# Experts of a four-layer transformer block on one core: VectorE multiplies Gelu and up before it splits the next weights

## The chip, the cores and the metric

The kernel runs on one core of a Trainium2 chip. Its time is the device time of one execution in microseconds; less is better. Each execution runs the whole program once, from the first load to the last store of the output.

## The reference, cut to what matters

Four blocks follow one another, each `x = layernorm(x + block(x))`: an attention in three parts, eight experts with a router, an attention with a memory, and the block that matters here, 16 experts that choose their tokens. It has 4096 tokens (the leading shape of its own set-up is overridden by the activations), 256 features and 1024 inner features:

```python
logits = flat_x @ gate_w.T
scores = softmax(logits).T                    # 16 experts x tokens
topk_weight, topk_idx = top_k(scores, C)      # C = 512 tokens for each expert
xg = flat_x[topk_idx]
g = einsum('ecd,eid->eci', xg, Wg)
u = einsum('ecd,eid->eci', xg, Wu)
h = gelu(g, approximate=False) * u
eo = einsum('eci,edi->ecd', h, Wd) * topk_weight[..., None]
out = zeros_like(flat_x).at[topk_idx].add(eo) + shared_expert(flat_x)
```

## The kernel before

The whole program is one function per stage, one after another. The change lies in `chosen_experts`, the last stage but one; `final_norm` follows it and reads what it adds up in HBM.

**Numbers in two parts.** Each factor of a matrix product is split into a high part in `fp32r` and the rest of it, also `fp32r`, and a product is made of three matmuls: high x high, high x low, low x high. ScalarE makes the high part by a copy (L3615), VectorE the low part by a subtraction of the high part from the whole (L3654, one helper `rest` for all of them). So there are `w_high` and `w_low` for gate and up weights, `wd_high` and `wd_low` for down weights, `x_high` and `x_low` for tokens, `h_high` and `h_low` for the product of Gelu and up.

**Work of one expert.** An expert j (0 or 1 in a pair, two sets of buffers) has 8 tiles of 128 inner features. For a tile f, TensorE makes gate ("g", six matmuls of 512 columns, L3590) and up ("u", six more). ScalarE takes Gelu of gate out of PSUM (L3634). VectorE multiplies Gelu by up, which it reads from PSUM, into `product` (step ("u", j, f), L3670). ScalarE copies `product` to `h_high`, VectorE subtracts it to `h_low`. When all 8 tiles are there, the down projection ("d") runs over 4 tiles of 128 tokens, 24 matmuls of 256 columns each (L3602), and VectorE multiplies each by the tokens' weights into `y` (L3681). GpSimd scatters `y` into the sum in HBM by an indirect DMA with addition (L3549), waits until the four scatters have landed, copies the next indices (L3539) and gathers the tokens of a later expert (L3542). TensorE transposes these (L3576, eight small matmuls) ahead of the next expert's tile 0.

**The order.** It is written out by hand as a list of spots, one order for each engine:

```python
for j in range(2):
    spots += [(j, f) for f in range(1, FT - 2)] + [("turns", 1 - j), (j, FT - 2), (j, FT - 1), (1 - j, 0), ("down", j)]
```

So expert j runs tiles 1 to 5, the transposes for the other expert, tiles 6 and 7, then tile 0 of the other expert, and then its own down projection. The body of the loop is a pair of experts; the loop runs 7 times, with a part of it laid ahead and the last pair written out after it. Each engine executes its own list strictly in order. Semaphores count the steps of a list, so that a wait for a step means that every step ahead of it in that list is done. Weights are split two spots ahead (`AHEAD = 2`, four buffers). Gate and up have two PSUM banks each, so TensorE may be up to two spots ahead of Gelu (gate) and of `product` (up).

For a spot ScalarE's list is Gelu, `w_high` of the tile two spots on, `wd_high`, `h_high`. VectorE's is `w_low` of the tile two spots on, `product`, `wd_low`, `h_low`. Tile 0 has no down weights to split; tile 1 splits two tiles of them. SP loads the gate and up weights of an expert when VectorE has made the last `w_low` (tile 7) of the expert that held the buffer, and the down weights after its last `wd_low`.

Of the kernel before, what the change touches and what calls it, by code (L numbers as in the profile page):

```python
# [3405 lines left out]
def chosen_experts(nc, io, scr):  # L3406
# [5 lines left out]
    WSLOTS, AHEAD = 4, 2  # L3412
    with ExitStack() as ctx:
# [4 lines left out]
        w_high, w_low = ([st.sb(f"{n}{k}", [P, 2, KD, P], F32R) for k in range(WSLOTS)] for n in ("w_high", "w_low"))  # L3418
        wd_high, wd_low = (st.sb(n, [P, FT, D], F32R) for n in ("wd_high", "wd_low"))
# [6 lines left out]
        h_high, h_low = (two(n, [P, FT, CAP], F32R) for n in ("h_high", "h_low"))  # L3426
# [7 lines left out]
        after = lambda j, f, n: ((number(j, f) + n) % (2 * FT) // FT, (number(j, f) + n) % FT)  # L3434
# [14 lines left out]
        pe_names, act_names, dve_names = [], [], []  # L3449
        for spot in spots:  # L3450
            if spot[0] == "turns":
                x = [(spot[1], m) for m in range(KD)]
                pe_names += [("turn", *n) for n in x]
                act_names += [("turn", *n) for n in x]
                dve_names += [("x_low", *n) for n in x]
            elif spot[0] == "down":
                pe_names += [("d", spot[1], a) for a in range(CT)]
                dve_names += [("y", spot[1], a) for a in range(CT)]
            else:
                pe_names += [("g", *spot), ("u", *spot)]  # L3460
                act_names += [("g", *spot), ahead_of(spot)] + [("wd", *spot)] * (spot[1] > 0) + [("h", *spot)]
                dve_names += [("w_low", *after(*spot, AHEAD)), ("u", *spot)] + [("wd_low", *spot)] * (spot[1] > 0) + [("h_low", *spot)]
        mm, act_s, dve_s = st.steps("mm", pe_names), st.steps("act", act_names), st.steps("dve", dve_names)
        FIRST = {(x, 0, m) for x in ("turn", "x_low") for m in range(KD)} | {(x, 0, f) for x in ("w", "w_low") for f in range(AHEAD + 1)}
        FIRST |= {(x, 0, 0) for x in ("g", "u", "h", "h_low")}
# [368 lines left out]
def build(nc, io):  # L3834
# [43 lines left out]
    with ExitStack() as kept:  # L3878
        hold_for_experts(nc, kept, scr)
        with ExitStack() as held:  # L3880
            scr["x3_turned"] = held.enter_context(nc.sbuf_tensor("x3_turned", [P, KD, N], F32))
            chunk_attention(nc, io, scr)
            shared_expert_and_choice(nc, io, scr)
        chosen_experts(nc, io, scr)
# [34 lines left out]
```

## Time and profile before

| | |
|---|---|
| median of three timed runs | 3719.9 us (3712.08, 3719.9, 3720.89) |
| the profiled execution | 3722.59 us, its span 3720.8 us |
| mean granted TensorE clock | 0.946 |
| TensorE, VectorE, ScalarE, GpSimd busy | 89%, 67%, 45%, 42% of the span |
| the experts' stage | first transposes at 3093.4 us, last `y` starts at 3681.5 us |
| `product`, `h_low` | 128 each, 680 and 693 ns |

A row of stretches holds, in this order: the stretch, its length, then for TensorE's matmuls, TensorE's weight loads, VectorE, ScalarE and GpSimd the busy us and the number of instructions, then the granted TensorE clock (1 is full speed), the share of time in which DMA engines were busy, and GB/s. A row of a timeline holds the start, the length (both us), the engine, the line of the code, the operation, output <- inputs, shapes, the number of merged instructions, and in brackets how long the engine was idle just before it and who ended that. PE is TensorE, DVE is VectorE, ACT is ScalarE, POOL is GpSimd, SPq is SP's queue. Matmuls are pipelined: one lasts 0.39 us in the record and the next starts 0.23 us after it, so the idle time in brackets counts from the recorded end.

### The profile page before, as it was taken

The page shows a single profiled execution, that of the slowest core. Times are in us where ns is not written, and L with a number is a line of the kernel's source. Part 1 is how long each engine was busy: PE and PEld are TensorE (multiplying, and loading weights), DVE is VectorE, ACT ScalarE, POOL GpSimd, SP SyncE. Part 2 cuts the span into 40 slices and gives each one's busy share as a digit, 9 for nine tenths or more (in the row PEclk, how much of TensorE's full clock was granted, in tenths as well). Part 3 has the DMA queues.
Part 4 walks back from the last instruction along what each step waited for, and adds up shares of the span by engine and source line. Part 5 has one row for each costly group of instructions (what it writes and reads, how often), then busy time and mean ns, then how long its engine had stood idle before and what let it go on. Part 6 is the DMA issues. An engine that isn't in the chain of part 4 may idle for free. (4 is left out here: it accounts for less than half of the span.)

```text
span 3720.8 us, 59887 instructions
## 1 busy us (share of the span) xinstructions
PE 3322.3 (89%) x20946; PEld 1853.6 (50%) x21026; DVE 2474.7 (67%) x4221; ACT 1680.8 (45%) x2668; POOL 1562.4 (42%) x1396
## 2 busy tenths in 40 slices
PE   8989999999999998999869956868788997999995
PEld 3322222222455454554545546634465476888884
DVE  3679999996666426666542267977786844565664
ACT  2247777776444433444213345511464213444444
POOL 3232222222788704888426604144563332323231
PEclk9989999999999999999969977889899998999997
DMA  8832322222012072111432241354553113443433
GB/s 207 226 114 70 77 72 66 66 66 71 26 46 84 13 237 80 51 46 53 140 102 86 86 157 54 141 144 110 150 171 107 46 35 119 107 128 102 127 100 102
DMA packets 314146, 370.69 MB, mean 100 GB/s; under 512 B 56434, under 2 KB 244868, under 8 KB 312900
## 3 DMA queue, kind: packets, MB, share of 16 engines
q1 hardware_dynamic: 268436, 304.79, 26.1%
q0 software_dynamic: 34592, 54.08, 7.3%
q10 hardware_dynamic: 10896, 8.92, 0.8%
q8 instruction: 132, 2.16, 0.2%
q14 instruction: 90, 0.74, 0.1%
HBM read 227.76 MB, written 127.27 MB: 95 GB/s over the span
## 5 line engine op out<-in xcount | busy, mean ns | idle before, releaser
L719 DVE TENSOR_REDUCE heads_mx<-modulated_ring 128x1 f32<-128x512 f32 x976 | 628.0, 683 | 36.8 <-PE modulated_ring L636 30.9
L709 ACT ACTIVATE modulated_probs<-modulated_scores 128x1024 f32<-128x1024 f32 x512 | 496.1, 1021 | 143.8 <-PE modulated_scores L657 143.7
L1183 POOL TENSOR_TENSOR causal_total<-causal_total,causal_probs 128x1024 f32<-128x1024 f32 x96 | 229.6, 2392 | 53.0 <-ACT causal_probs L1090 44.7
L1183 POOL TENSOR_TENSOR meta_total<-meta_total,meta_probs 128x1024 f32<-128x1024 f32 x96 | 229.6, 2392 | 52.8 <-ACT meta_probs L1090 44.5
L3549 POOL DMA_INDIRECT scratch_acc<-expert_y,expert_idx x64 | 100.7, 1573 | 358.0 <-DVE expert_y L3681 337.0
L1112 DVE TENSOR_REDUCE meta_mx<-meta_maxima 128x2 f32<-128x1024 f32 x120 | 146.8, 1223 | 108.6 <-PE meta_maxima L975 108.6
L1112 DVE TENSOR_REDUCE causal_mx<-causal_maxima 128x2 f32<-128x1024 f32 x120 | 146.8, 1223 | 108.0 <-PE causal_maxima L975 108.0
L3590 PE MATMUL expert_bank<-expert_x_high,expert_w_high 128*128 128x512 f32 x512 | 202.2, 395 | 3.7 <-DVEq L65 2.2
L3590 PE MATMUL expert_bank<-expert_x_low,expert_w_high 128*128 128x512 f32 x512 | 200.6, 392 | 0.0
L3590 PE MATMUL expert_bank<-expert_x_high,expert_w_low 128*128 128x512 f32 x512 | 200.4, 391 | 0.0
L1090 ACT ACTIVATE causal_probs<-causal_scores 128x1024 f32<-128x1024 f32 x128 | 125.3, 1024 | 140.2 <-PE causal_scores L1003 134.1
L1090 ACT ACTIVATE meta_probs<-meta_scores 128x1024 f32<-128x1024 f32 x128 | 125.3, 1024 | 138.1 <-PE meta_scores L1003 133.2
L666 PE MATMUL modulated_acc<-modulated_probs,modulated_v 128*32 128x512 f32 x1280 | 170.5, 605 | 0.0
L3602 PE MATMUL expert_bank<-expert_wd_high,expert_h_high 128*128 128x256 f32 x512 | 147.2, 288 | 17.3 <-DVE expert_h_low L3654 15.0
L657 PE MATMUL modulated_scores<-modulated_q,modulated_k 128*128 128x512 bf16 x590 | 158.2, 382 | 4.7 <-issue 3.2
L3634 ACT ACTIVATE expert_gelu<-expert_bank 128x512 f32<-128x512 f32 x128 | 74.9, 585 | 170.9 <-PE expert_bank L3590 170.6
L3602 PE MATMUL expert_bank<-expert_wd_low,expert_h_high 128*128 128x256 f32 x512 | 145.7, 285 | 0.0
L3602 PE MATMUL expert_bank<-expert_wd_high,expert_h_low 128*128 128x256 f32 x512 | 145.7, 285 | 0.0
L1673 PE MATMUL top_ups<-top_wgu,top_xT 128*128 x284 | 142.3, 624 | 1.7 <-ACT top_xT L1721 1.7
L3615 ACT ACTIVATE expert_h_high<-expert_product 128x512 fp32r<-128x512 f32 x128 | 80.9, 632 | 135.9 <-DVE expert_product L3670 135.9
L636 PEld LDWEIGHTS modulated_ring<-modulated_k,modulated_q 64*128 64x128 bf16 x640 | 31.2, 93 | 215.5 <-DVE heads_mx L719 186.9
L636 PE MATMUL modulated_ring<-modulated_k,modulated_q 64*128 64x512 bf16 x640 | 127.3, 390 | 10.2 <-DMA modulated_v<-scratch_v 7.0
(591 smaller groups left out, 8211.2 us busy)
## 6 DMA issues: line engine op xcount, KB each, us to landing
scratch_v<-proj_v SPq DMA_DIRECT2D x8, 1024.0 KB, 6.6
ahead_ctx<-scratch_ctx SPq DMA_DIRECT2D x16, 512.0 KB, 5.5
scratch_M<-steps_snap SPq DMA_DIRECT2D x16, 512.0 KB, 3.1
chunk_raw_v<-scratch_v SPq DMA_DIRECT2D x64, 128.0 KB, 2.8
chunk_mem<-scratch_M SPq DMA_DIRECT2D x32, 256.0 KB, 3.0
first_wgu<-x_WgT SPq DMA_DIRECT2D x8, 1024.0 KB, 4.9
first_wgu<-x_WuT SPq DMA_DIRECT2D x8, 1024.0 KB, 7.0
first_wd<-x_WdT SPq DMA_DIRECT2D x8, 1024.0 KB, 5.6
```

The source lines that it names most:

```text
L636: nc.tensor.matmul(ring[bank_of["max", 4 * m + j]][:], qs[s][first(j), place(j), t * P:(t + 1) * P], ks[s][first(j), place(j), keys * CH:( ...
L657: last = nc.tensor.matmul(sc[i][:, x, :], ks[s][:, o, t * P:(t + 1) * P], qs[s][:, o, half * CH:(half + 1) * CH], start=True, stop=True)
L666: last = nc.tensor.matmul(acc[32 * j:32 * j + 32, :], vs[g % SLOTS][:, t, j, :], probs[u % NPROBS][j // 2][:, j % 2, :], start=(t == 0), s ...
L709: nc.scalar.activation(probs[u % NPROBS][i][:], sc[i][:], ACT.Exp, scale=SCALE).then_inc(s_exp, 1)
L719: V.tensor_reduce(mx[h % 2][:, x // 2, 1 - j % 2, j // 2, x % 2:x % 2 + 1], ring[bank_of["max", 4 * m + j]][:], AX.X, ALU.max).then_inc(s_ ...
L1090: nc.scalar.activation(probs[u % NPROBS][:], sc[u % 2][:], ACT.Exp, scale=SCALE).then_inc(s_exp, 1)
L1112: V.tensor_reduce(mx[g % 2][:, x // 2, :, x % 2], maxima_at(m)[:], AX.X, ALU.max).then_inc(s_red, 1)
L1183: G.tensor_tensor(total[g % 2][:], total[g % 2][:], probs[u % NPROBS][:], ALU.add).then_inc(s_add, 1)
L1673: last = nc.tensor.matmul(ups[i % 2][:], xT[i % 2][:, kd, :], wgu[:, kd, bass.ds(e, 1), :].rearrange("p e n -> p (e n)"), start=(kd == 0), ...
L3549: added[j].done(G.indirect_dma_start(out=scr["acc"], out_offset=bass.IndirectOffsetOnAxis(ap=idx[j][a][:], axis=0), in_=y[j][:, a, :], in_ ...
L3590: last = nc.tensor.matmul(bank[2 * of + m % 2][:], w[:, of, kd, :], x[:, kd, :], start=(kd == 0 and n == 0), stop=(kd == KD - 1 and n == 2))
L3602: last = nc.tensor.matmul(bank[4 + m % 2][:, 0:D], h[:, f, toks], w[:, f, :], start=(f == 0 and n == 0), stop=(f == FT - 1 and n == 2))
```

## The change

VectorE's list for a spot gets another order. `product` comes first, and `w_low` of the tile two spots on comes second; `wd_low` and `h_low` stay third and fourth. The lists of the other engines, the waits in front of each step, the buffers and the number of instructions stay. What waits for `w_low` or for `product` waits for another count of the same semaphore. The same list serves the part ahead of the loop, the loop and the part after it.

```diff
             else:
                 pe_names += [("g", *spot), ("u", *spot)]
                 act_names += [("g", *spot), ahead_of(spot)] + [("wd", *spot)] * (spot[1] > 0) + [("h", *spot)]
-                dve_names += [("w_low", *after(*spot, AHEAD)), ("u", *spot)] + [("wd_low", *spot)] * (spot[1] > 0) + [("h_low", *spot)]
+                dve_names += [("u", *spot), ("w_low", *after(*spot, AHEAD))] + [("wd_low", *spot)] * (spot[1] > 0) + [("h_low", *spot)]
```

## Rows read from the trace of the kernel before

**Rows 1.** Busy time by stretch, 100 us of the experts' stage (columns under the table above).
```profile
3300.00:3400.00 100.00, 96.02 (x564) 84.14 (x563) 58.49 (x101) 43.75 (x87) 30.02 (x32) 1.00 0.45 121
```

**Rows 2.** TensorE's waits, 3125 to 3655 us: total, times, longest.
```profile
PE expert_bank L3602 <- DVE expert_h_low L3654: 15.0, 15, 1.7
...
PE expert_bank L3576 <- DMA expert_xg<-scratch_x,expert_idx: 5.4, 12, 0.7
...
PE expert_bank L3576 <- DVE expert_h_low L3654: 1.4, 2, 0.7
```

**Rows 3.** Timeline of VectorE, one spot: start, length, operation.
```profile
3329.68 0.69 DVE L3654 TENSOR_TENSOR expert_w_low<-first_wgu,expert_w_high 128x512 fp32r<-128x512 f32 x1 [0.31 <-ACT expert_w_high L3615]
3330.29 0.68 DVE L3670 TENSOR_TENSOR expert_product<-expert_gelu,expert_bank 128x512 f32<-128x512 f32 x1
3330.89 0.42 DVE L3654 TENSOR_TENSOR expert_wd_low<-first_wd,expert_wd_high 128x256 fp32r<-128x256 f32 x1
3331.67 0.69 DVE L3654 TENSOR_TENSOR expert_h_low<-expert_product,expert_h_high 128x512 fp32r<-128x512 f32 x1 [0.36 <-ACT expert_h_high L3615]
```

**Rows 4.** Timeline of ScalarE, the same spot.
```profile
3328.55 0.58 ACT L3634 ACTIVATE expert_gelu<-expert_bank 128x512 f32<-128x512 f32 x1
3329.03 0.62 ACT L3615 ACTIVATE expert_w_high<-first_wgu 128x512 fp32r<-128x512 f32 x1
3329.55 0.41 ACT L3615 ACTIVATE expert_wd_high<-first_wd 128x256 fp32r<-128x256 f32 x1
3331.01 0.63 ACT L3615 ACTIVATE expert_h_high<-expert_product 128x512 fp32r<-128x512 f32 x1 [1.05 <-DVE expert_product L3670]
3331.54 0.58 ACT L3634 ACTIVATE expert_gelu<-expert_bank 128x512 f32<-128x512 f32 x1
```

**Rows 5.** Timeline of TensorE, a spot and the start of down.
```profile
3305.09 0.39 PE L3590 MATMUL expert_bank<-expert_x_high,expert_w_low 128*128 128x512 f32 x1
...
3307.81 0.39 PE L3590 MATMUL expert_bank<-expert_x_high,expert_w_low 128*128 128x512 f32 x1
3309.27 0.38 PE L3602 MATMUL expert_bank<-expert_wd_high,expert_h_high 128*128 128x256 f32 x1 [1.08 <-DVE expert_h_low L3654]
3309.49 0.28 PE L3602 MATMUL expert_bank<-expert_wd_low,expert_h_high 128*128 128x256 f32 x1
3309.61 0.28 PE L3602 MATMUL expert_bank<-expert_wd_high,expert_h_low 128*128 128x256 f32 x1
```

**Rows 6.** Timeline of TensorE and VectorE, the stage's last spot.
```profile
3665.51 0.39 PE L3590 MATMUL expert_bank<-expert_x_high,expert_w_low 128*128 128x512 f32 x1
...
3666.10 0.69 DVE L3670 TENSOR_TENSOR expert_product<-expert_gelu,expert_bank 128x512 f32<-128x512 f32 x1 [0.26 <-PEq L65]
```

**Rows 7.** Timeline of VectorE, the last `h_low` ahead of down.
```profile
3308.45 0.69 DVE L3654 TENSOR_TENSOR expert_h_low<-expert_product,expert_h_high 128x512 fp32r<-128x512 f32 x1 [0.36 <-ACT expert_h_high L3615]
```

**Rows 8.** Issue of a weights load on SP's queue; the page's landing time.
```profile
3336.64 0.37 SPq L3518 DMA_DIRECT2D first_wgu<-x_WgT  x1
...
first_wgu<-x_WuT SPq DMA_DIRECT2D x8, 1024.0 KB, 7.0
```

**Rows 9.** Timeline of GpSimd and TensorE, from a scatter to the transposes.
```profile
3322.45 1.55 POOL L3549 DMA_INDIRECT scratch_acc<-expert_y,expert_idx  x1 [1.32 <-DVE expert_y L3681]
3326.96 0.83 POOL L3539 COPY expert_idx<-chosen_rows 128x1 int32 x4 [2.96 <-PE expert_bank L3590]
...
3332.43 0.96 POOL L3542 DMA_INDIRECT expert_xg<-scratch_x,expert_idx  x1 [0.30 <-issue]
...
3335.32 1.09 PE L3576 MATMUL expert_bank<-expert_ident,expert_xg 128*128 128x128 f32 x8 [0.65 <-DMA expert_xg<-scratch_x,expert_idx]
```

**Rows 10.** GpSimd beside an idle VectorE; all gathers: shortest, median, longest ns.
```profile
3090.90 0.55 POOL L3539 COPY expert_idx<-chosen_rows 128x1 int32 x4
...
3095.70 0.95 POOL L3542 DMA_INDIRECT expert_xg<-scratch_x,expert_idx  x1 [0.30 <-issue]
...
L3542 POOL DMA_INDIRECT expert_xg<-scratch_x,expert_idx x64: 944/985/1407, 3086.0 to 3620.7; - x64
```

## The prediction

> **What bounds the kernel now.** I read the stretches by engine first. In the stage of the chosen experts TensorE is busy for 96 of 100 us at a granted clock of 1.00, VectorE for 58 and ScalarE for 44 [rows 1]. So in this stage only an idle stretch of TensorE is worth anything. Next I read TensorE's waits between 3125 and 3655 us: 15.0 us in 15 waits ahead of the down projection, one per expert, all for `h_low`, and 6.8 us in 14 waits ahead of the transposes [rows 2]. There is none ahead of gate or up. The second kind is put down to the gather in 12 cases and to a `h_low` long done in 2.
>
> Why is `h_low` late, if VectorE is 42% idle? The order of instructions shows it. A spot is gate and up of one tile of 128 features. On VectorE `w_low` starts at 3329.68, `product` at 3330.29, `wd_low` at 3330.89, `h_low` at 3331.67 [rows 3]; on ScalarE two Gelus start at 3328.55 and 3331.54, with `w_high` at 3329.03, `wd_high` at 3329.55 and `h_high` at 3331.01 between them [rows 4]. From start to start that is a closed ring: Gelu to `w_high` 0.48, to `w_low` 0.65, to `product` 0.61, to `h_high` 0.72, to the next Gelu 0.53, together 2.99 us. `product` stands behind `w_low`, which needs `w_high`, which stands behind Gelu; and the next Gelu stands behind `h_high`, which needs `product`. TensorE needs 3307.81 - 3305.09 = 2.72 us for the twelve matmuls of a spot [rows 5]. The ring loses 0.27 us per spot, and no bank wait shows because the lag stays under the two-bank slack. It shows at the down projection, which needs the last `h_low`. TensorE starts its last up matmul at 3307.81 and the first down matmul at 3309.27 [rows 5], where the spacing inside a group is 0.23.
>
> **The change, part by part.** No instruction is added, removed or resized. In each of 128 spots `product` and `w_low` change places on VectorE; the lists of TensorE and ScalarE stay.
>
> Take s as the start of the last up matmul of tile (j,7). The new chain is:
> - `product` waits for that matmul. The one place where it does so now, without `w_low` ahead of it, is the last spot: 3665.51 to 3666.10, 0.59 us [rows 6]. So `product` starts at s+0.59.
> - `w_low` follows 0.61 later, the start spacing of two such operations [rows 3], and `wd_low` at +0.61 again. Their inputs are there: gate is six matmuls, 1.36 us, ahead of up, so Gelu starts near s+0.59-1.36 = s-0.77, `w_high` 0.48 and `wd_high` 1.00 after that [rows 4].
> - `wd_low` takes 0.42; operations overlap by 0.08 (0.69 long, next start 0.61 later), so `h_low` can start 0.34 after `wd_low`, at s+0.59+0.61+0.61+0.34 = s+2.15. `h_high` isn't late: `product`+0.72, and `h_low` +0.66 after it [rows 3, 4], is s+1.97.
> - From the start of `h_low` to the first down matmul is 3309.27 - 3308.45 = 0.82 [rows 5, 7]: s+2.97.
>
> TensorE itself is there after the next expert's tile 0 (2.72) and one spacing (0.23): s+2.95. So the stall falls to about 0.02. Per spot VectorE needs 0.60+0.61+0.34+0.60 = 2.15 and ScalarE 0.48+0.52+0.33+0.53 = 1.86, both under 2.72, so both follow TensorE and what they lose at the transposes (two `x_low` of `h_low`'s kind, 1.2 to 1.4) is made good before tile 7: TensorE's own stop there, plus 0.57 of slack in each of two spots.
>
> What it is worth: a wait in the list is idle time after an end, and 0.39 (one matmul's length) less 0.23 (the spacing) belongs to the same loss. 15 x (1.00 + 0.16) = **17.4 us**. After a stall the second down matmul also comes 0.22 after the first and not 0.12 [rows 5]; since `h_low` will land just in time I leave this 15 x 0.10 = 1.5 out, as an upper bound. The sixteenth expert's down has no tile beneath it; its chain (0.59, `h_high`, `h_low`) stays, and so do the head and the tail of the stage.
>
> What now waits: `product` waits for TensorE and `w_low` is behind it. It starts at s+1.20 and could be used by TensorE at s+2.02; the gate that reads it, two spots on, starts at s+2.95. The cover is 0.93 us; beyond it each spot would pay the excess. Also behind it are SP's loads: the next-but-one expert's gate and up weights are issued when tile 7's `w_low` is done, at 3336.64 now [rows 8], later by some 0.6 relative to TensorE. They land in 7.0 us [rows 8] and are read nine spots later, 9 x 2.72 = 24 us at least. Nothing. The issues of the down weights follow `wd_low` and move as little.
>
> The gather is where a gain could go. POOL's scatter after the last down tile (3322.45), four index copies (3326.96) and four gathers (the last 3332.43, 0.96 long) lead to the transposes at 3335.32, ahead of which TensorE is idle for 0.65 [rows 9]. This chain starts from `y`, behind the down projection, so all of it moves with TensorE; removing a stall ahead of down doesn't lengthen the wait. What may change is POOL's own pace: copies and gathers take 6.43 us here, but 5.75 (3090.90 to 3096.65) when VectorE is nearly idle [rows 9, 10]. VectorE's density rises by 2.99/2.72, 10%. I add 10% of the 0.68 difference, 0.07 x 14 = **1.0 us** lost. Bounds: all contention gone, 0.68 x 14 = 9.5 gained; every gather at the longest of the 64, 1.407 against a median of 0.985, 4 x 0.42 = 1.69 per expert, 23.6 lost [rows 10].
>
> The Trainium skill bears on this place (SBUF — State Buffer, "SBUF: two separate sides"): a VectorE operation with two SBUF inputs and a GpSimd operation that reads SBUF exclude each other, the later one blocking fully. `w_low`, `wd_low` and `h_low` are of that kind, `product` reads PSUM and isn't. The trace agrees as far as it goes: copies and gathers are longer beside a busy VectorE [rows 9, 10]. By the rule, the block of three that the new order makes could hold POOL longer than 10%; the sum would then be that of the second and third rival below, and not the 1.0 us.
>
> Sum: 17.4 - 1.0 = 16.4 us. The profiled execution took 3722.6 (span 3720.8 and 1.8 around it) and would take 3706.2; the median of the three timed runs is 2.7 lower, 3719.9, so I predict **3703.5 us**. The final normalisation starts 16.4 earlier and keeps its length.
>
> **Rivals.**
> - *A part of the stall stays.* If VectorE's operations followed each other by their full lengths (0.68, 0.69, 0.42) after the wait, `h_low` would start 0.23 later, and 15 x 0.25 = 3.8 us stay: 3707. For it: the margin of my sum is -0.02, so every small error counts in full. Against it: starts 0.61 apart in all rows with work queued.
> - *The gathers take it.* The block of three two-input operations falls on the gather chain, and each chain grows by half of the bound, 0.84 us: 11.8 us lost, 3714. For it: the contention is there now; against it: VectorE's work per expert is the same.
> - *Slower, by the same place.* If every chain grew by over 17.4/14 = 1.24 us the kernel would be slower; at the full bound of 1.69 the loss is 23.6 and the time 3726. Against it: with VectorE 58% busy the median gather takes 0.985 against a shortest of 0.944 [rows 10]. This is where the port rule of the Trainium skill (SBUF — State Buffer, "SBUF: two separate sides") leads if every gather meets a two-input operation.
> - *`w_low` starves gate.* The excess over 0.93 us times 112 spots; one tenth of excess is 11 us. VectorE's queue behind `product` would have to be late by more than a whole operation, for which no row speaks.
> - *The gathers are relieved.* With VectorE now in step with TensorE its idle 0.57 per spot lies in one piece; half of the 9.5 us is gained: 3698.
> - *No effect.* The ring would have to be closed elsewhere. ScalarE's sum of 1.86 leaves no place for that.
>
> **How the numbers follow.** Forecast (3699 to 3706) 0.66; part of the stall stays (to 3710) 0.12; gathers take a part (3708 to 3716) 0.10; gathers take all 0.02; `w_low` starves gate 0.02; no effect 0.01; relieved (3692 to 3699) 0.07. The three runs of before lie 9 us apart, so each bound is moved by some us. Range 3696 to 3711. What can be told from no change is 0.3%, 11 us, so faster means under 3708.7: 0.66 + 0.07 + most of 0.12 = 0.83; within 0.13; slower 0.04.
>
> **What the changed profile would show.** Gelus 2.72 apart and no longer 2.99 within an expert, up to delays at the transposes; `product` idle for TensorE's up matmul, `w_low` no longer waiting for `w_high`; TensorE's wait for `h_low` near 0 in place of 15.0; the wait ahead of the transposes still 6 to 8 us in 14 places; the index copies and gathers near 6.5 us; no wait of gate for `w_low`. I am wrong if `h_low` still ends after TensorE's tile 0, or if the last gather ends later against the last `y`.

## The result, and the profile after

The changed kernel takes **3696.27 us** (median of 6 runs, 3694.46 to 3703.18), beside 3720.47 us of the kernel before (6 runs, 3712.08 to 3721.22): ratio 0.9942, 95% interval 0.9929 to 0.9954, so 17 to 26 us faster. The forecast was 3703.5, a gain of 16.4. The time lies at the low end of the range of 3696 to 3711, 0.3 us above its bound. It falls into the band of the rival "the gathers are relieved" (3692 to 3699) and not into that of the forecast (3699 to 3706), and the interval leaves the forecast gain just out.

The profiled execution took 3695.68 us, with a span of 3693.9 and a mean granted clock of 0.946, the same as before. Its span is 26.9 us shorter. Where do they lie? First the tile views: the transposes that open the stage (their first start) and `expert_y`, which closes it (its last start). The kernel before:

```profile
L3576 PE MATMUL expert_bank<-expert_ident,expert_xg x128: 272/273/477, 3093.4 to 3625.0; 128*128 128x128 f32 x128
...
L3681 DVE TENSOR_SCALAR expert_y<-expert_bank,chosen_weights x64: 482/484/486, 3132.0 to 3681.5; 128x256 f32<-128x256 f32 x64
```

The changed kernel:

```profile
L3576 PE MATMUL expert_bank<-expert_ident,expert_xg x128: 270/273/477, 3087.3 to 3601.0; 128*128 128x128 f32 x128
...
L3681 DVE TENSOR_SCALAR expert_y<-expert_bank,chosen_weights x64: 482/484/486, 3123.8 to 3654.8; 128x256 f32<-128x256 f32 x64
```

From the one to the other the stage took 3681.5 - 3093.4 = 588.1 us and now takes 567.5: **20.6 us** less. 6.1 us lie ahead of the stage, where the two kernels have the same instructions in the same order, and 0.2 behind it. The 6.1 are not the change's, as the first experiment shows.

Inside the stage, the stretch of [rows 1] in the changed kernel. TensorE (first busy column) goes from 96.02 to 99.05 of 100 us:

```profile
3300.00:3400.00 100.00, 99.05 (x567) 86.36 (x566) 60.23 (x107) 48.94 (x98) 32.74 (x36) 1.00 0.44 116
```

TensorE's waits and VectorE's for `product`, 3125 to 3635 us, which answer to [rows 2]:

```profile
DVE expert_product L3670 <- PE expert_bank L3590: 48.2, 45, 2.4
DVE expert_product L3670 <- ACT expert_wd_high L3615: 36.3, 71, 1.5
...
PE expert_bank L3576 <- DMA expert_xg<-scratch_x,expert_idx: 3.7, 10, 1.1
...
PE expert_bank L3576 <- DVE expert_w_low L3654: 1.5, 1, 1.5
```

The 15.0 us of TensorE for `h_low` are gone, with no row left of that kind. `product` now waits, 84.5 us in all, which costs nothing: that is VectorE standing ready for TensorE. (71 of the waits are put down to `wd_high`, on which `product` doesn't depend: it had ended long before, and what came last was the up matmul.) The wait ahead of the transposes is 5.2 us where it was 6.8.

The chain of one tile 7, for [rows 3, 4, 7]. VectorE and ScalarE, with the Gelus of tile 7 and of the next expert's tile 0, 2.73 us apart:

```profile
3326.90 0.58 ACT L3634 ACTIVATE expert_gelu<-expert_bank 128x512 f32<-128x512 f32 x1
...
3328.36 0.69 DVE L3670 TENSOR_TENSOR expert_product<-expert_gelu,expert_bank 128x512 f32<-128x512 f32 x1 [0.49 <-ACT expert_wd_high L3615]
3328.97 0.68 DVE L3654 TENSOR_TENSOR expert_w_low<-expert_wgu,expert_w_high 128x512 fp32r<-128x512 f32 x1
3329.09 0.63 ACT L3615 ACTIVATE expert_h_high<-expert_product 128x512 fp32r<-128x512 f32 x1 [0.78 <-DVE expert_product L3670]
3329.57 0.42 DVE L3654 TENSOR_TENSOR expert_wd_low<-first_wd,expert_wd_high 128x256 fp32r<-128x256 f32 x1
3329.63 0.58 ACT L3634 ACTIVATE expert_gelu<-expert_bank 128x512 f32<-128x512 f32 x1
3329.91 0.69 DVE L3654 TENSOR_TENSOR expert_h_low<-expert_product,expert_h_high 128x512 fp32r<-128x512 f32 x1
```

and TensorE, which answers to [rows 5], from the last up matmul of tile 7 (s = 3327.76) to the down projection:

```profile
3327.76 0.39 PE L3590 MATMUL expert_bank<-expert_x_high,expert_w_low 128*128 128x512 f32 x1
...
3330.48 0.39 PE L3590 MATMUL expert_bank<-expert_x_high,expert_w_low 128*128 128x512 f32 x1
3330.72 0.38 PE L3602 MATMUL expert_bank<-expert_wd_high,expert_h_high 128*128 128x256 f32 x1
3330.94 0.28 PE L3602 MATMUL expert_bank<-expert_wd_low,expert_h_high 128*128 128x256 f32 x1
3331.06 0.28 PE L3602 MATMUL expert_bank<-expert_wd_high,expert_h_low 128*128 128x256 f32 x1
```

`product` at s+0.60, `h_low` at s+2.15, down at s+2.96, 0.24 after the matmul ahead of it. The second down matmul still comes 0.22 after the first.

GpSimd's chain, which answers to [rows 9], with the VectorE operation that runs beside the index copies:

```profile
3309.00 1.55 POOL L3549 DMA_INDIRECT scratch_acc<-expert_y,expert_idx  x1 [1.32 <-DVE expert_y L3681]
3313.47 0.54 POOL L3539 COPY expert_idx<-chosen_rows 128x1 int32 x4 [2.93 <-PE expert_bank L3590]
...
3318.74 0.95 POOL L3542 DMA_INDIRECT expert_xg<-scratch_x,expert_idx  x1 [0.30 <-issue]
```

```profile
3313.26 0.69 DVE L3670 TENSOR_TENSOR expert_product<-expert_gelu,expert_bank 128x512 f32<-128x512 f32 x1 [0.20 <-ACT expert_wd_high L3615]
```

The four copies take 0.54 us, not 0.83. Here the chain lasts 3318.74 + 0.95 - 3313.47 = 6.22 us, where it was 6.43.

Added up from the starts of the matmuls, and counting each gap above the spacing of 0.23, the stage's 20.6 us are: 17.4 ahead of the 16 down projections; 1.4 ahead of the transposes (15 gaps, 9.0 us before, 7.6 now); 0.3 at the stage's head; and 1.5 in the last down projection, where the kernel before ran for 3.4 us at half the granted clock (1.2 instead of 2.4 GHz). Three us of that projection, before and after (the clock is the third number from the end; in the kernel before it was 0.50 from 3670 to 3672 us):

```profile
3671.00:3674.00 3.00, 3.00 (x19) 3.00 (x19) 0.48 (x1) 0.00 (x0) 0.00 (x0) 0.68 0.00 0
```

```profile
3643.00:3646.00 3.00, 3.00 (x25) 3.00 (x26) 0.00 (x0) 0.00 (x0) 0.00 (x0) 1.00 0.03 5
```

### The profile page after: what moved, and what is told of

Read it like the earlier page. It is cut to its first block and busy times, and to the rows that moved or that the text cites. A ratio compares the mean times of both kernels' runs of the same rounds, so it can differ in the third digit from the quotient of the medians.

```text
span 3693.9 us, 59887 instructions
## 1 busy us (share of the span) xinstructions
PE 3319.1 (90%) x20946; PEld 1854.4 (50%) x21026; DVE 2461.6 (67%) x4221; ACT 1684.3 (46%) x2668; POOL 1559.3 (42%) x1396
## 5 line engine op out<-in xcount | busy, mean ns | idle before, releaser
L3670 DVE TENSOR_TENSOR expert_product<-expert_gelu,expert_bank 128x512 f32<-128x512 f32 x128 | 88.0, 688 | 95.4 <-PE expert_bank L3590 56.6
```

## The experiments

Every kernel ran in five rounds beside the kernel before. "Stage" is the time from the first transpose to the last `expert_y`, as above: 588.1 us before, 567.5 after the change. Runs 1 to 4 shared one chip (before 3719.75 us), runs 5 to 8 another (before 3718.94 us).

**1. The changed kernel again**, with no edit.

> The changed kernel once more, to separate what repeats from what doesn't. In its first profile the stage of the experts (first to last matmul) is 20.6 us shorter than before, and another 6.1 us are gone ahead of the stage, where no instruction differs. Theory: the change is worth the 20.6 us of the stage, of which 17.4 are the waits ahead of the down projections; the rest is variation between executions. Then the stage takes 567 us within 1.5 again, the waits ahead of down are 0 again, while the time ahead of the stage may come out anywhere between the two traces. Rival: the shorter list order also shortens what lies ahead of the stage; then the stage starts near 3087 us again and the time is again 24 to 25 us under that of before.

Measured: 3699.02 us (3696.36 to 3703.15), ratio 0.9949 [0.9934, 0.9964]. The rows of the stage:

```profile
L3576 PE MATMUL expert_bank<-expert_ident,expert_xg x128: 270/273/472, 3093.4 to 3606.5; 128*128 128x128 f32 x128
...
L3681 DVE TENSOR_SCALAR expert_y<-expert_bank,chosen_weights x64: 483/484/485, 3130.1 to 3661.7; 128x256 f32<-128x256 f32 x64
```

The stage starts at 3093.4 again, as before the change: the 6.1 us ahead of it are a difference between executions (over the ten profiles it starts between 3085.8 and 3093.4). The stage takes 568.3 us, 19.8 less than before, though the half clock is back in its last down projection: 1.5 us are lost there and 0.8 more are gained at the transposes (gaps 6.8). With the clock left out, the change's own gain in the stage is 19.1 us (20.6 - 1.5) in the first profile and 19.8 in this one: 17.4 at down, 1.4 to 2.3 at the transposes, the rest at the head.

**2. Open the ring on ScalarE, not on VectorE.** To open the ring is to take one operation out of the loop from Gelu to the next Gelu. VectorE's order is that of before; on ScalarE `w_high` goes ahead of Gelu.

```diff
-act_names += [("g", *spot), ahead_of(spot)] + ...
+act_names += [ahead_of(spot), ("g", *spot)] + ...
-dve_names += [("u", *spot), ("w_low", *after(*spot, AHEAD))] + ...
+dve_names += [("w_low", *after(*spot, AHEAD)), ("u", *spot)] + ...
```

> VectorE keeps the order of before (w_low, product, wd_low, h_low); instead ScalarE makes w_high of the tile two spots on ahead of Gelu and no longer behind it. Theory of the ring: w_high no longer stands between Gelu and product, so the ring is Gelu, product, h_high, w_high, next Gelu: 0.63+0.72+0.54+0.52 = 2.4 us, under TensorE's 2.72, and the waits ahead of down vanish as well: 17 to 20 us gained, about 3702. Rival: what costs is that product stands behind w_low on VectorE, whatever ScalarE does; then nearly nothing is gained, 3718 to 3721, and TensorE still waits 15 us for h_low.

Measured: 3699.37 us (3690.33 to 3702.25), ratio 0.9949 [0.9932, 0.9965]; stage 566.8. TensorE's waits in the stage:

```profile
PE expert_bank L3576 <- DMA expert_xg<-scratch_x,expert_idx: 5.0, 6, 0.9
PE expert_bank L3576 <- DVE expert_w_low L3654: 1.3, 7, 0.2
```

The wait for `h_low` is gone here too, and Gelus start 2.73 us apart within an expert (3312.54, 3315.27), though `product` still follows `w_low` on VectorE. Two edits that have nothing in common but the opened ring give the same stage within 0.7 us. `product` first is thus one way out and not the cause by itself. `h_low` ends earlier here, and the second down matmul comes after 0.12: that returns 1.5 us, the upper bound that the prediction left out. The transposes give 8.6 us of gaps, 1.0 more than after the change, so the two cancel in part.

**3. `product` first only in tile 7.**

```diff
-dve_names += [("u", *spot), ("w_low", *after(*spot, AHEAD))] + ...
+low_of = [("w_low", *after(*spot, AHEAD))]
+dve_names += low_of * (spot[1] != FT - 1) + [("u", *spot)] + low_of * (spot[1] == FT - 1) + ...
```

> The order of before in all spots but tile 7, where product comes ahead of w_low. Theory of the ring: the lag has built up over tiles 1 to 6 at 0.27 us each; the swap in one spot saves only 2.51-2.18 = 0.33 us between the last Gelu and h_low (product follows Gelu by 0.63 instead of 1.13, but w_low now lies between product and h_low). So about 0.8 of the 1.16 us per down projection stay: 5 us gained, 3715. Rival: only the place of w_low in the last spot counts, as that h_low is what TensorE waits for; then all of the 17 us are gained, 3703.

Measured: 3704.9 us (3702.38 to 3712.66), ratio 0.9968 [0.9958, 0.9977]; stage 574.9. (L3603 and L3655 are the down matmul and the subtraction, one line further down.)

```profile
PE expert_bank L3577 <- DMA expert_xg<-scratch_x,expert_idx: 5.7, 13, 0.7
PE expert_bank L3603 <- DVE expert_h_low L3655: 1.7, 8, 0.3
```

One eighth of the edit removes 12.7 of the 17.4 us at down. The expectation (3715) was wrong, and the result lies nearer to its rival (3703). The arithmetic of the expectation was wrong: with `w_low` out of the path, the way from tile 7's Gelu to its `h_low` is shorter by 0.85 us (3.12 to 2.27, means of experts 2 to 15), not by 0.33. Tile 7 of one expert in the kernel before, whose last up matmul starts at 3305.09 [rows 5]:

```profile
3305.33 0.58 ACT L3634 ACTIVATE expert_gelu<-expert_bank 128x512 f32<-128x512 f32 x1
3307.07 0.68 DVE L3670 TENSOR_TENSOR expert_product<-expert_gelu,expert_bank 128x512 f32<-128x512 f32 x1
```

and in this run:

```profile
3295.63 0.39 PE L3591 MATMUL expert_bank<-expert_x_high,expert_w_low 128*128 128x512 f32 x1
3295.93 0.58 ACT L3635 ACTIVATE expert_gelu<-expert_bank 128x512 f32<-128x512 f32 x1
3296.66 0.68 DVE L3671 TENSOR_TENSOR expert_product<-expert_gelu,expert_bank 128x512 f32<-128x512 f32 x1
3298.20 0.68 DVE L3655 TENSOR_TENSOR expert_h_low<-expert_product,expert_h_high 128x512 fp32r<-128x512 f32 x1
```

Gelu is as late in both, 0.24 and 0.30 us behind the last up matmul; `product` comes 1.98 and 1.03 us behind it, `h_low` 3.36 [rows 7] and 2.57.

Is only the last spot at fault, then, and not the lag that the ring builds up? The traces say no. In the kernel before `product` starts 0.86, 1.13, 1.41, 1.68 and 1.95 us behind the last up matmul of tiles 1 to 5, and after TensorE's stop at the transposes 1.59 and 1.86 behind that of tiles 6 and 7 (means of experts 2 to 15): 0.27 more at each spot, as the prediction has it. In this run the first six are the same within 0.02, and tile 7 has 0.88. In the changed kernel all are 0.59 to 0.66. There the way from tile 7's Gelu to `h_low` is nearly as long as before, 3.00 us for 3.12, but Gelu starts 0.86 us ahead of the last up matmul and not 0.12 behind it. So of the 1.11 us by which `h_low` comes earlier in the changed kernel 0.98 is the lag. The single swap leaves the lag of the first six tiles and cuts the way behind it. Both remove most of one and the same stall; they are not shares of it that add up.

This run also bears on the gaps ahead of the transposes. Its index copies take 0.78 to 1.10 us in all 14 chains, as before the change, and its gaps are 8.7 us, near the 9.0 of before, though the stalls at down are mostly gone. So the shorter gaps don't come from the shorter stalls. Nor do they come from shorter copies alone: in run 2 the copies take 0.54 to 0.59 us in 13 of 14 chains, and the gaps are 8.6 us.

**4. The transposes one spot later**, on all engines, in the changed kernel.

```diff
-spots += [(j, f) for f in range(1, FT - 2)] + [("turns", 1 - j), (j, FT - 2), (j, FT - 1), (1 - j, 0), ("down", j)]
+spots += [(j, f) for f in range(1, FT - 1)] + [("turns", 1 - j), (j, FT - 1), (1 - j, 0), ("down", j)]
```

> The changed kernel with the transposes for the next expert one spot later, behind tile 6 instead of tile 5. Theory: the 0.3 to 0.55 us that TensorE still loses ahead of the transposes is the gathers landing too late; 2.72 us more hide it in all experts but the two odd ones also, 7.6 us off the changed kernel: about 3689. Rival: VectorE then has two x_low between tile 6 and tile 7 and can't make that good before the last h_low, so a wait ahead of down comes back, 0.3 to 0.6 us in each of 15 places, and the gain is under 3 us.

Measured: 3693.89 us (3685.97 to 3697.95), ratio 0.9933 [0.9917, 0.9949]; stage 565.1.

```profile
PE expert_bank L3590 <- DVE expert_x_low L3654: 1.0, 6, 0.2
```

The gap ahead of the transposes is gone (0.1 us in all), but the gate of the next expert's tile 0 now comes too soon behind `x_low`: 0.3 us in 15 places, with 0.10 more at the second matmul. Against run 1, which has the half clock in its last down projection as this one has, the stage is 3.2 us shorter: about half of the gap's 6.8 us is given back. That lies between the two expectations, and the rival's mechanism isn't seen: no wait ahead of down comes back. What comes back is at the gate, 4.4 us of late starts and 1.5 at the second matmuls; in return the second down matmul comes after 0.12 here, worth 1.4. Moving the gather's reader later helps; moving `x_low` with it doesn't.

**5. `w_low` last**, to see how much of its cover is real.

```diff
-dve_names += [("u", *spot), ("w_low", *after(*spot, AHEAD))] + ... + [("h_low", *spot)]
+dve_names += [("u", *spot)] + ... + [("h_low", *spot), ("w_low", *after(*spot, AHEAD))]
```

> VectorE's order is product, wd_low, h_low, and w_low of the tile two spots on last. It tests the cover of w_low that the prediction gave as 0.93 us. w_low then starts at s+2.58 (s is the start of the tile's last up matmul) and TensorE could use it at s+3.40, 0.45 us after it wants it. Theory: gate now waits about 0.45 us for w_low in three places per expert (tiles 3, 5 and tile 0 of the next), each followed by a slower second matmul; the wait ahead of the transposes shrinks by 0.5, as TensorE gets there later. Net 13 to 17 us slower than the changed kernel in the stage, about 3711. Rival: VectorE has 20% idle time per spot and w_low is made two spots ahead, so its place in the list doesn't matter; then it is within 2 us of the changed kernel, 3697.

Measured: 3724.15 us (3719.24 to 3727.83), ratio 1.0017 [1.0008, 1.0026]; stage 591.0, 23.5 us more than after the change (22.7 more than run 1, with the same half clock), and 2.9 more than before it.

```profile
PE expert_bank L3590 <- DVE expert_w_low L3654: 16.8, 40, 0.7
```

One of the places: `w_low` starts late and holds up the gate's first matmul, whose successor too comes after 0.33 and not 0.23.

```profile
3305.00 0.69 DVE L3654 TENSOR_TENSOR expert_w_low<-first_wgu,expert_w_high 128x512 fp32r<-128x512 f32 x1
```

```profile
3304.93 0.39 PE L3590 MATMUL expert_bank<-expert_x_high,expert_w_low 128*128 128x512 f32 x1
3305.91 0.49 PE L3590 MATMUL expert_bank<-expert_x_high,expert_w_high 128*128 128x512 f32 x1 [0.58 <-DVE expert_w_low L3654]
3306.24 0.39 PE L3590 MATMUL expert_bank<-expert_x_low,expert_w_high 128*128 128x512 f32 x1
```

The cover of 0.93 us is real and finite: two operations later, `w_low` starves the gate in 45 places, at tiles 3, 5 and 0 as expected. The size was too low by 6 to 10 us. The expectation had 0.45 us for each place, 20 us; counted from the starts they are 24.8, as at tile 0 the matmuls start 0.93 to 0.98 us apart and not 0.23. With 4.7 for the slower second matmuls, less 6.7 that vanish ahead of the transposes and 1.4 at the second down matmuls, this gives 21.4 of the 22.7.

**6 and 7. Transposes between gate and up of tile 6**, on TensorE alone, in the kernel before and in the changed one. The same edit in both:

```diff
-pe_names += [("turn", *n) for n in x]
...
-pe_names += [("g", *spot), ("u", *spot)]
+turns = [("turn", 1 - spot[0], m) for m in range(KD)] * (spot[1] == FT - 2)
+pe_names += [("g", *spot)] + turns + [("u", *spot)]
```

> The kernel before with one edit on TensorE alone: the transposes for the next expert run between gate and up of tile 6 and no longer ahead of gate, 1.36 us later. Theory: in the kernel before TensorE's 9 us ahead of the transposes cost nothing, as the ring of VectorE and ScalarE ends last at the down projection; they vanish, and the wait for h_low grows from 1.16 to 1.7 us on average: 0 to 2 us gained, 3719. Rival: the two waits are separate losses that add, and the 8 us are gained here too: 3712.

> The same edit on the changed kernel: transposes between gate and up of tile 6. Moving them behind all of tile 6 made up for the gathers but left gate of tile 0 waiting for x_low by 0.3 us in 15 places. Theory: 1.36 us of delay hide the usual 0.3 to 0.55 us of gather and leave x_low in time, so TensorE's waits ahead of the transposes go to 0 to 1 us in sum and none comes at tile 0: the stage falls from 567 to 560 us, 3689. Rival: ScalarE's Gelu of tile 6 is held up behind x_high and the loss comes back at the down projection; then the stage stays above 564.

Measured, in the kernel before: 3719.15 us (3712.55 to 3722.07), ratio 0.9999 [0.999, 1.0008]; stage 588.2.

```profile
PE expert_bank L3602 <- DVE expert_h_low L3654: 24.9, 15, 1.7
```

In the changed kernel: 3691.18 us (3687.88 to 3695.91), ratio 0.993 [0.9917, 0.9944]; stage 561.1, with gaps of 0.4 us ahead of the transposes and these waits of TensorE at its end, the first of them ahead of the last down projection, which has no tile beneath it:

```profile
PE expert_bank L3602 <- DVEq L65: 2.2, 1, 2.2
PE expert_bank L3590 <- DVE expert_wd_low L3654: 0.3, 1, 0.3
```

Theory held in both, and both rivals fell: Gelu of tile 6 starts 1.4 us later in the changed kernel, and no stall at down follows. The pair shows the ring most plainly. While it is closed, a gap of 9 us taken away from TensorE ahead of the transposes comes back ahead of down: 24.9 us of waits for `h_low` where there were 15.0, and the time is the same. With it open the same edit is worth 6.4 us of the stage, 7.2 against run 1, which has the same half clock. The two waits have causes of their own, as the gap ahead of the transposes stays at 7.6 us when the ring is open, but while it is closed they don't add: TensorE's stop of 0.64 us per expert there gives the ring time to catch up. Without the stop tile 7's `product` starts 2.57 us behind the last up matmul, where it was 1.86.

**8. As 7, and in tile 7 `w_low` after `h_low`**: there `w_low` has room, and `h_low` comes a little earlier.

```diff
+low_of = [("w_low", *after(*spot, AHEAD))]
-dve_names += [("u", *spot), ("w_low", *after(*spot, AHEAD))] + ... + [("h_low", *spot)]
+dve_names += [("u", *spot)] + low_of * (spot[1] != FT - 1) + ... + [("h_low", *spot)] + low_of * (spot[1] == FT - 1)
```

> As half_turns, and in tile 7 alone w_low comes after h_low, so that h_low is ready 0.17 us earlier. In the changed kernel the first down matmul isn't late (0.24 after the one ahead of it), but the second still comes 0.22 after the first and not 0.12. Theory: that 0.10 is a weight load that could not start early because h_low was only just in time; with h_low 0.17 earlier the gap is 0.12 in 15 places, 1.5 us off the stage of half_turns: 558.5, 3687. Rival: the 0.22 belongs to the switch from 512 to 256 columns; then it stays.

Measured: 3689.48 us (3684.83 to 3692.65), ratio 0.9923 [0.991, 0.9937]; stage 558.1, 3.0 less than run 7. The start of a down projection:

```profile
3295.45 0.28 PE L3603 MATMUL expert_bank<-expert_wd_high,expert_h_high 128*128 128x256 f32 x1
3295.57 0.28 PE L3603 MATMUL expert_bank<-expert_wd_low,expert_h_high 128*128 128x256 f32 x1
```

The second matmul comes after 0.12, not 0.22: 1.4 us over 15 experts. So the rival, by which the 0.22 belongs to the switch from 512 to 256 columns, falls. `h_low` starts 0.97 us ahead of down here and 0.83 in run 7; that the cause is a weight load, as the expectation says, isn't shown. Another 1.5 us are the half clock, which doesn't occur in this execution and did in run 7. The median is the lowest of all, 29 us under the kernel before; from that of run 7 the intervals don't tell it apart.

## Why the prediction was right, and where it was wrong

- **The closed ring, and its 17.4 us.** Right in mechanism and size: down's gaps lost 17.4 us, 17.2 of them in the 15 places that the sum counts. The lag grows by 0.27 a spot in the trace of before and is gone after (run 3), run 2 opens the ring on the other engine with the same gain, and run 6 shows the lag moving when the ring stays closed.
- **The new chain.** Right: s+0.59, s+2.15 and s+2.97 were forecast, s+0.60, s+2.15 and s+2.96 came. The rival in which a part of the stall stays fell with it.
- **The second down matmul, up to 1.5 us, left out.** Right: it stayed at 0.22 in 14 of 15 places. Runs 2, 4, 5 and 8 collect it.
- **`w_low`'s cover of 0.93 us.** Right: no gate waits. Run 5 shows what lies beyond it, 22.7 to 23.5 us.
- **The gather, the step that failed.** Its term was "10% of the 0.68 difference, 0.07 x 14 = **1.0 us** lost". The gaps ahead of the transposes shrank instead, by 1.4 us in one profile and 2.3 in the other: the term has the wrong sign and is off by 2.4 to 3.3 us. (The wait ahead of the transposes, forecast at 6 to 8 us, was 5.2.) The chain from the first copy to the end of the last gather became shorter by 0.09 us in both profiles (6.48 to 6.38 and 6.39 in the mean), which is 1.3 us over 14 chains. How dense VectorE is doesn't give that. Its operations meet the copies at other places: the copies went from 0.78 to 1.08 us in 14 chains to 0.54 in 11 of 14. In the old order `w_low` fell on them in every chain (it starts between 0.32 us ahead of them and 0.09 behind), in the new one `product`. Where a subtraction starts while they run, they still take over 1 us, as `w_low` at 3173.47 makes these do:

```profile
3173.12 1.07 POOL L3539 COPY expert_idx<-chosen_rows 128x1 int32 x4 [2.98 <-PE expert_bank L3590]
```

Over all ten profiles, 140 chains, the copies' time goes by when the subtraction that they meet starts, counted from their own start:

```
subtraction starts               it lasts       copies take    they end after its end
0.54 us before, and earlier      0.68 to 0.69   0.54 to 0.55   -
0.52 to 0.01 us before           0.68 to 0.69   0.57 to 1.08   0.40 to 0.42
0.00 to 0.13 us after            0.69 to 0.72   1.00 to 1.10   0.27 to 0.29 (one 0.41)
0.27 to 0.37 us after            0.68 to 0.70   1.01 to 1.09   0.04 to 0.05
0.34 to 0.37 us after (wd_low)   0.42           0.81 to 0.83   0.04 to 0.05
0.37 us (three) and later        0.42 to 0.72   0.54           -
```

One copy takes 0.54 / 4 = 0.135 us. They stand still while a subtraction runs, and what is left of them follows its end: about three, two, or a part of the last. The Trainium skill (SBUF — State Buffer, "SBUF: two separate sides") says that of a VectorE operation with two SBUF inputs and a GpSimd operation that reads SBUF the one that starts first blocks the other for its whole length. The trace agrees where the subtraction comes first. The other direction is hardly seen: a subtraction that starts 0.37 to 0.39 us after the copies, which run to 0.54, is at most 0.03 us longer, and a later one not at all. The prediction cited the rule and drew two rivals with a loss from it, and its own term from density; laid over the operations that come to lie side by side, it points to shorter copies.

The shorter copies account for little of the gain, though. 0.3 us in the mean (0.94 to 0.65) times 14 is 4 us of GpSimd's time, but the first gather starts 1.33 us after the first copy before the change and 1.26 after it, so that most of it goes into a longer pause; the four gathers take 5.14 and 5.12 us. Run 2, with short copies, has a chain of 6.50 us and gaps of 8.6. One of the 14 chains takes 7.2 us in both profiles of the changed kernel, with a gap of 1.7 us behind it; why is open. What exactly moved the gaps by 1.4 to 2.3 us stays open. The rival "the gathers are relieved" had this sign, with half of 9.5 us as its size.
- **Left out altogether.** 1.5 us of half clock in the last down projection of the profile of before, and 0.3 at the head. The half clock came and went between executions and isn't the change's.
- **From the stage to the median.** The stage's own gain is 19.1 to 19.8 us. The first comparison gave 24.2, the second 20.7, each with an interval some 9 to 11 us wide that holds both; the second's, 13 to 25 us, holds the forecast of 16.4 too. What remains of the first, 5 us, is the size of what varied ahead of the stage (6.1 us between two profiles). That it is the same thing wasn't shown. So the forecast of the stage was 2.7 to 3.4 us short, and the rest of the 7.2 us between 3703.5 and 3696.27 lies outside what was reasoned about: that the time still fell into the range, by 0.3 us, was luck as much as the sum.

## What to carry to other kernels

When an engine that isn't busy is late, write down the starts along two engines and close the loop: if the sum of the steps exceeds the time of the engine that should set the pace, moving one operation out of the loop, on either engine, is worth the lag, and closing other gaps before that is worth nothing. Read the loss where it lands. Then look at the next reader of what was moved back: here `w_low` had room for one operation ahead of it, and not for three. Where GpSimd works beside VectorE, line up which operation falls on which in the new order, don't scale by how busy VectorE is, and follow the chain to its end before counting a shorter piece of it as a gain.

## What the runs showed of the hardware

- Four index copies of GpSimd take 0.54 us beside `product`, which reads one operand from PSUM. Where a subtraction of two SBUF operands runs in their first 0.36 us, they take up to 1.10.
- A matmul released by a late operand is followed by the next after 0.10 us more than usual: 0.22 and not 0.12 at down, 0.33 and not 0.23 at the gate. At down this is so even where the first came on time (0.24), and it goes when `h_low` is earlier (0.97 us ahead of down and not 0.83).
- The last down projection has a stretch of some 3.4 us at half the clock in seven of the ten executions (granted clock 0.68 in a 3-us stretch) and none in three, with TensorE idle for 2.3 to 2.7 us ahead of the projection in all ten. It costs 12 x (1 - 0.88) = 1.4 us by this row of the kernel before:

```profile
3670.00:3682.00 12.00, 11.48 (x85) 11.28 (x84) 1.93 (x4) 0.00 (x0) 4.64 (x3) 0.88 0.20 22
```
